# Wide attention: the bf16 copy of a key chunk, made a round later from SBUF

**Trace summary.** The page is one execution under the profiler, slowest core; times in us unless marked ns, Lnnn a source line. Parts: engine busy times, 40 slices in busy tenths (PEclk is TensorE's granted clock), DMA queues, the critical chain, the costliest instruction groups (busy, mean ns, idle before and its releaser), DMA issues.

```text
span 3723.7 us, 58225 instructions
## 1 busy us (share of the span) xinstructions
PE 3381.1 (91%) x21696; PEld 1317.0 (35%) x21696; DVE 2540.3 (68%) x4290; ACT 2265.4 (61%) x2759; POOL 2413.0 (65%) x1549
## 2 busy tenths in 40 slices
PE   5867999999999899978999999999999999999999
PEld 2332222222222234423344444444444444444444
DVE  6858888888888735965666666666666666665842
ACT  4757888888888863665555555555555555554422
POOL 3124665656656502108898898989989899899800
PEclk8968999999999999979999999999999999999999
DMA  4220002002000100623444444444444444456100
GB/s 137 54 40 15 1 1 37 1 8 30 1 1 1 53 1 5 224 77 81 88 98 97 103 95 92 103 97 98 99 92 99 102 96 95 93 125 150 28 0 6
DMA packets 106448, 244.52 MB, mean 66 GB/s; under 512 B 13476, under 2 KB 29942, under 8 KB 105494
## 3 DMA queue, kind: packets, MB, share of 16 engines
q0 software_dynamic: 32400, 117.98, 16.5%
q1 hardware_dynamic: 73772, 122.82, 11.6%
HBM read 88.15 MB, written 34.64 MB: 33 GB/s over the span
## 4 chain that ended last, share of the span: by engine, by line
PE 63%; DVE 10%; issue 6%; POOL 6%; ACT 5%; DMA 3%; SPq 0%; POOLq 0%; DVEq 0%; ACTq 0%
PE PS L2440 15%; PE PS L1646 10%; PE PS L2414 8%; PE PS L1591 7%; POOL att_total L2289 5%; PE PS L2369 4%; PE PS L1623 4%; DVE att_top_piece L1878 3%; DMA k_xn<-att_prob 3%; PE PS L2387 2%; DVE att_top_piece L2641 2%; PE PS L546 2%; PE PS L340 2%; PE PS L559 1%; PE PS L348 1%
## 5 line engine op out<-in xcount | busy, mean ns | idle before, releaser
L2289 POOL TENSOR_TENSOR att_total<-att_total,att_prob 128x1024 f32<-128x1024 f32 (+1 forms) x537 | 1321.4, 2461 | 129.7 <-ACT att_prob L2568 93.0
L2641 DVE TENSOR_REDUCE att_top_piece<-PS 128x1 f32<-128x512 f32 (+1 forms) x1560 | 969.1, 665 | 352.6 <-PE PS L2369 350.0
L2568 ACT ACTIVATE att_prob<-PS 128x1024 f32<-128x1024 f32 x816 | 793.0, 1022 | 628.3 <-PE PS L2414 536.4
L1781 ACT ACTIVATE att_prob<-PS 128x1024 f32<-128x1024 f32 (+2 forms) x912 | 892.1, 1004 | 171.8 <-PE PS L1623 168.9
L1878 DVE TENSOR_REDUCE att_top_piece<-PS 128x1 f32<-128x512 f32 (+1 forms) x1459 | 905.4, 665 | 130.5 <-PE PS L1591 125.4
L2440 PE MATMUL PS<-att_prob,att_vals 128*64 128x512 f32 x3264 | 794.8, 607 | 5.4 <-issue 4.6
L1646 PE MATMUL PS<-att_prob,cross_Vst 128*32 128x256 f32 (+1 forms) x5544 | 506.9, 431 | 2.4 <-issue 0.5
L1493 POOL TENSOR_TENSOR att_stage<-att_stage,att_run 128x512 f32<-128x512 f32 x150 | 190.9, 1273 | 403.0 <-ACT att_stage L1760 402.8
L2369 PE MATMUL PS<-att_k_top,att_q_top 64*128 64x512 bf16 (+1 forms) x1664 | 326.1, 390 | 117.8 <-DVE att_top_piece L2641 107.7
L1591 PE MATMUL PS<-cross_Kstack,cross_Qmax 49*128 49x512 bf16 (+1 forms) x1664 | 323.3, 386 | 96.0 <-DVE att_top_piece L1878 33.5
L2414 PE MATMUL PS<-att_q_hi,att_k_hi 64*128 64x512 f32 x1632 | 397.2, 483 | 10.5 <-ACT att_prob L2568 7.8
(11 more groups left out here) (324 smaller groups left out, 3465.8 us busy)
## 6 DMA issues: line engine op xcount, KB each, us to landing
k_xn<-att_prob POOLq DMA_DIRECT2D x225, 512.0 KB, 4.6
att_vals<-values SPq DMA_DIRECT2D x192, 256.0 KB, 2.7
values<-att_prob SPq DMA_DIRECT2D x14, 1024.0 KB, 4.1
values<-cross_Vall SPq DMA_DIRECT2D x10, 1024.0 KB, 4.2
cross_Kstack<-kparts SPq DMA_DIRECT2D x36, 204.0 KB
f_w<-in_f_w SPq DMA_DIRECT2D x24, 256.0 KB, 4.1
kparts<-cross_Vst SPq DMA_DIRECT2D x24, 128.0 KB, 1.8
att_vals<-values SPq DMA_DIRECT2D x16, 192.0 KB, 3.2
```

The costliest lines, as they stand in the source:

```text
L1781: act.activation(prob[:, j % RING, par, :, lo:HALF], PS[:, 2 * (e % 2):2 * (e % 2) + 2, lo:HALF], ACT.Exp, scale=scale).then_inc(exped, 1)
L2289: pool.tensor_tensor(so_far, so_far, prob[0:rows, j % RING, :, :], ALU.add).then_inc(summed, 1)
L2568: act.activation(prob[:, j % RING, :, :].rearrange("p a b -> p (a b)"), PSf[:, b:b + 2 * HALF], ACT.Exp, scale=scale).then_inc(exped, 1)
L2641: dve.tensor_reduce(top_piece[:, n % 2, s * QT + qt, c:c + 1], PS[:, bank_of(item, s), 0:w], AX, ALU.max).then_inc(dve_freed, 1)
```

**Old kernel.**

- time, median of 3 runs: 3730.92 us (3727.69 to 3734.76)
- profiled execution: its time, its span: 3725.45 us, 3723.7 us
- TensorE busy: 3381.1 us (91%)
- VectorE busy: 2540.3 us (68%)
- ScalarE busy: 2265.4 us (61%)
- GpSimd busy: 2413.0 us (65%)
- copy k_top from PSUM (L2539), number: 104
- wide attention: copies of a finished unit, first and last start: 1814.2 us and 3539.3 us, 16 of them

**Computes.**

```python
q = query @ w_q
kv = context @ w_kv
k, v = jnp.split(kv, 2, axis=-1)
...
scores = jnp.einsum('bhqd,bhkd->bhqk', q, k) * SCALE
attn = jax.nn.softmax(scores, axis=-1)
out = jnp.einsum('bhqk,bhkd->bhqd', attn, v)
...
return out @ w_out + b_out
```

**Change tried.** ScalarE no longer makes k_top right after k_raw, except for the keys of the first pair and the last chunk of each pair (260 keys). For the others it counts the chunk as kept when k_raw is written, and makes k_top from k_raw at the head of `round_hi`, in the next round, where it waits for that copy before it writes k_hi. A new semaphore, `topped`, counts these copies, and the bf16 scores of the pair wait for it.

```diff
+    def top_later(item):
+        return item[1] > 0 and item[2] < KF - 1
+
+    top_number = {item: i + 1 for i, item in enumerate(item for items in hi_of for item in items if top_later(item))}
...
-                        if n % HALVES == 0:
+                        if n % HALVES == 0 and not top_later(("k", p, c)):
                             pe.wait_ge(kept, hi_count[("k", p, c)])
+                        if n % HALVES == 0 and top_later(("k", p, c)):
+                            pe.wait_ge(topped, top_number[("k", p, c)])
...
                 elif kind == "k":
                     c, to = chunk(item[2]), later_columns(item[2])
-                    act.activation(k_raw[n % 2][:, to], PS[:, bank_of(item), 0:to.stop - to.start], ACT.Copy)
-                    act.activation(k_top[:, c], PS[:, bank_of(item), 0:c.stop - c.start], ACT.Copy).then_inc(kept, 1)
+                    raw = act.activation(k_raw[n % 2][:, to], PS[:, bank_of(item), 0:to.stop - to.start], ACT.Copy)
+                    if top_later(item):
+                        raw.then_inc(kept, 1)
+                    else:
+                        act.activation(k_top[:, c], PS[:, bank_of(item), 0:c.stop - c.start], ACT.Copy
+                                       ).then_inc(kept, 1)
...
             def round_hi(item):
                 c = chunk(item[2])
+                if top_later(item):
+                    act.wait_ge(kept, hi_count[item])
+                    act.activation(k_top[:, c], k_raw[item[1] % 2][:, later_columns(item[2])], ACT.Copy
+                                   ).then_inc(topped, 1)
+                    act.wait_ge(topped, top_number[item])
                 act.wait_ge(dve_freed, dve_count[item])
                 act.activation(k_hi[item[1] % 2][:, c], k_step[item[1] % 2][:, c], ACT.Copy
                                ).then_inc(hi_rounded, 1)
```

More of the change, by code:

```diff
@@ L2168, in wide_heads_and_experts @@
         side_filled, kept, dve_freed = m.sem("side_filled"), m.sem("kept"), m.sem("dve_freed")
-        hi_rounded, lo_left = m.sem("hi_rounded"), m.sem("lo_left")
+        hi_rounded, lo_left, topped = m.sem("hi_rounded"), m.sem("lo_left"), m.sem("topped")
         negated, top_ready = m.sem("negated"), m.sem("top_ready")
```

**Predicted.** TensorE was taken to set the pace in the wide attention. Of 84 x 0.50 = 42 us at most, some 15% off left about 35: 3731 - 35 = 3696 us, 3685 to 3717 in 8 of 10 cases.

**Outcome.** New time over old: 0.9888, so faster.

The changed kernel takes 3687.76 us, median of 4 runs (3687.26 to 3693.97), beside 3732.84 us for the kernel before (4 runs, 3727.69 to 3735.81). The ratio is 0.9888, interval 0.9873 to 0.9903: 41.8 us of 3733 (36 to 47). The two medians alone differ by 45.1 us; gains are given here by the recorded ratio.

The account below looks back on a forecast made before the run.

Parts of the forecast that it names:

- The cause: Wide attention: TensorE's score matmuls wait 105.0 us for VectorE's reductions, queued behind a subtraction that starts after ScalarE's bf16 copy.
- The step of 0.50 us a chunk: Key chunks: subtraction, reductions and TensorE's next matmul come about 0.50 us earlier; 84 x 0.50 = 42 us at most.
- The step that the moved copy costs nothing in its new round: ScalarE, next round before k_hi: the added copy, about 0.63 us, fits into 2.40 us idle before the next exponential.
- The discount of 15%: Changed key chunks: some 15% taken off the 42 us gain, leaving about 35 us.
- The first reason: Changed key chunks: not each ends in TensorE's wait; with GpSimd's closeness to the limit, some 15% off.
- the second: GpSimd's running sums come close to the limit: waits for ScalarE, about 0.94 us a chunk, halve; shares the 15% off.
- The way to a slower kernel: ScalarE's next round: moved copy delays exponentials by 0.63 us, 84 x 0.63 = 53 us against 42, about 3742 us; slower: 0.04.

**Why the prediction was right.**

The forecast was 3696 us, 35 us less than before. Measured were 3687.76 us beside 3732.84, by the ratio a gain of 41.8 us (36 to 47). (A max tile, below, is a tile of bf16 scores; VectorE's reductions take the row maxima from it and so free its PSUM banks.)

**The cause.** ScalarE's second copy of a key chunk stood between its first copy and VectorE's subtraction, the last reader of the PSUM bank. TensorE, whose next max tile needs that bank and one that a reduction behind the subtraction frees, waited for it. The change lets the subtraction start 0.49 us earlier, on 84 chunks, and TensorE's total wait for VectorE's reductions fell from 105.0 to 64.6 us, 40.4 us, while the time fell by 41.8.

That it is this wait was shown by moving it both ways:

| kernel | TensorE's wait for the reductions, us | time against the kernel before, us |
|---|---|---|
| a third copy ahead of the release | 145.8 | +43.6 |
| copy from SBUF, subtraction waits for it | 125.8 | +15.7 |
| before | 105.0 | 0 |
| changed for chunks 8 to 11 | 91.4 | -17.9 |
| changed for chunks 0 to 7 | 78.2 | -30.6 |
| changed | 64.6 | -41.8 |
| copy from SBUF in the old round, subtraction doesn't wait | 64.6 | -47.0 |
| second max tile ahead of the key chunk, copy as before | 31.6 | -73.1 |

The right column is the ratio, less 1, times the time before in the same comparison; its interval is about 5 us to either side. From row to row the two columns move together: against the kernel before, the change of the wait and the change of the time agree within 7 us.

**The step of 0.50 us a chunk** (the forecast read it from the starts of the two copies on the timeline of one chunk) held: 0.49 us on the timeline after, the same between the medians over the chunks (1.12 and 0.63 us from the raw copy to the subtraction), and 0.48 us a chunk in the waits. The second copy's own 0.59 us would have been too much, because its start overlaps the first copy's end. The Trainium skill, "ScalarE: Activation LUTs", section "What ACT_TABLE_LOAD costs", says that an activation with constants for scale and bias takes 186 ns + 0.833 ns an element and that such instructions back to back overlap by about 93 ns: an estimate from that page is 0.61 us for 512 elements, and 0.52 us from start to start. The traces here agree, with 0.60 and 0.50 us.

**The step that the moved copy costs nothing in its new round** held. It takes 0.63 us in a round in which ScalarE had been idle for 2.40 us before its next exponential, and 1.21 us of idle time are left there. It need not have been moved at all: with the copy kept in its old round, reading SBUF, and only the subtraction's wait taken off it, the kernel took 3683.51 us; with that wait put back it took 3747.11. So the remedy was whom VectorE waits for, not the round.

**The discount of 15%** was the term that was mis-sized: 7 of 42 us were taken off, for chunks that don't end in the wait and for GpSimd, and about 0 were lost (41.8 us measured, though the interval down to 36 doesn't exclude a small loss). The first reason didn't occur: 83 of TensorE's 115 waits before stand behind a key chunk, about one for each of the 84, and their median fell from 0.88 to 0.39 us, while the 29 behind query items and in a unit's first rounds kept a median of 0.88. Of the second, the forecast had the size right, that half of GpSimd's wait for ScalarE would go: it went from 79.6 to 44.0 us. What was wrong is that this costs time; GpSimd took the faster rounds out of its idle time. With the order of the items changed instead, the kernel was 73.1 us faster, as much as TensorE's wait fell (73.4 us), with GpSimd busy for 95% of the stage. But the limit is there. With one more GpSimd pass a chunk, which brings it to 97%, the kernel before took 3755 us and the changed one 3760: TensorE's wait was shorter there too, by 37.5 us, but ScalarE's wait for the sums that GpSimd issues grew from 202.5 to 264.5 us.

**The way to a slower kernel**, that the moved copy pushes the next exponentials back by its 0.63 us a chunk, didn't occur, for the 1.21 us that are left.

What the change left over was the rest of the same wait. Putting the round's second max tile ahead of the key chunk took 73 us off the kernel before, and the change on top of that order brought nothing (3655 and 3657 us), since no matmul then waits for the subtraction. With the second max tile ahead of the query and output items too, the changed kernel took 3645.46 us. The Trainium skill, "Perfetto Trace Analysis", section "Optimization Strategy", says that the same gap, repeated on the engine that should be saturated, can mean too little SBUF or PSUM for the next tile. The gap of 0.88 us a chunk, in a ring of three banks, looks like that, though a fourth bank was not tried; here it went without one, by a good half through an earlier release and nearly wholly through another order.

**What to carry to other kernels.**

When a busy engine waits for a buffer, look at what the buffer's last reader waited for: work that merely stands in the same engine's queue ahead of the release can be moved behind it, and what it cost there is the distance between the starts on the timeline (0.50 us here), not its duration (0.59). Before that, ask whether the next user needs that buffer at all, since another order of two independent items was worth nearly twice the change and made it needless. An engine that is busy for over 90% need not be the limit; give it more work and see, since here the same 42 us were there with GpSimd at 93% and not seen any more at 97%.

**What the runs showed of the hardware.**

A copy of 128x512 float32 to bf16 by ScalarE took 0.59 us from PSUM and 0.63 us from SBUF, a difference of 0.04 us. Two copies in a row started 0.50 us apart where they were independent, and 0.63 us apart where the second read what the first had written, 0.13 us more. That this is the wait for the first one's end, and not the other source, is likely but not parted: an exponential behind the copy from SBUF started 0.54 us after it, before its end (2297.94 and 2298.48 us). ScalarE's copy from SBUF and VectorE's subtraction of the same k_raw ran side by side (2297.94 and 2297.95 us) at 0.63 and 0.69 us, as each did alone.
